# Sorted-slot experts: gates of four tiles placed sooner, results added to the token rows by accumulating scatters

## The edit

The gate's weights and the tables are loaded in the cross-attention stage; a tile's gates take eight matmuls; the gates and the ranking of tiles 0 to 3 come ahead of those of tiles 4 to 7; weights are converted in another order; one dense item moves from ahead of the slots to behind them; there are six gather buffers, the first three in a table's room, and their gathers do not wait for the last weights. The scratch tensor of the results starts as a copy of the token rows, each scatter adds to it in device memory and is issued after the one before has landed, and the sums are read back straight into the token rows. The core of the diff:

```diff
-CROSS_E, FRONT, BACK = (4, 2, 3), (4, 2, 3, 5, 6), (0, 1, 7)
+CROSS_E, FRONT, BACK = (4, 2, 3), (4, 2, 3, 5), (6, 0, 1, 7)
...
@@ cross_attention, SyncE: the gate's weights and the tables are loaded at its start @@
+            sp.dma_start(top["wg_raw"][:], w_gate).then_inc(top["tab_in"], 16)
+            sp.dma_start(top["bg"][:], b_gate.to_broadcast([P, E])).then_inc(top["tab_in"], 16)
+            sp.dma_start(top["pred"][:], before).then_inc(top["tab_in"], 16)
+            sp.dma_start(top["tab"][:], table).then_inc(top["tab_in"], 16)
+            sp.dma_start(top["mat"][:].rearrange("p n q -> p (n q)"), sums).then_inc(top["tab_in"], 16)
...
-                sp.dma_start(top["xd"][(t - 1) * P:t * P, :], nt2.row(t)).then_inc(top["xd_in"], 16)
+                for rows in (top["xd"], top["yd"]):
+                    sp.dma_start(rows[(t - 1) * P:t * P, :], nt2.row(t)).then_inc(top["xd_in"], 16)
...
@@ cross_attention, ScalarE and VectorE, in its last step @@
+            act.wait_ge(top["tab_in"], 80)
+            nc.scalar.activation(top["wg"][:, :, 0:E], top["wg_raw"][:], ACT.Copy).then_inc(top["wg_hi"], 1)
+                    nc.vector.tensor_tensor(top["wg"][:, :, E:], top["wg_raw"][:], top["wg"][:, :, 0:E].bitcast(F32),
+                                            ALU.subtract).then_inc(top["wg_lo"], 1)
...
@@ experts, buffers @@
-        gathered_x = [raw[:, i, :] for i in range(3)]
+        gathered_x = [flat_places[:, i * D:(i + 1) * D] for i in range(3)] + [raw[:, i, :] for i in range(3)]
+        RX = len(gathered_x)
...
@@ experts, SyncE @@
-            bias_row(5, E, be_in[1])
-            for m in range(2 * C, 3 * C):
-                load(m)
-            bias_row(0, 2, be_in[1])
-            for m in range(3 * C, UNITS):
-                load(m)
-            sp.wait_ge(item_done, NF + NS)
+            for m in range(2 * C, 4 * C):
+                load(m)
+            bias_row(5, E, be_in[1])
+            bias_row(0, 2, be_in[1])
+            for m in range(4 * C, UNITS):
+                load(m)
             for i in range(4):
                 sp.wait_ge(scattered[i], 16 * len(range(i, NS, 4)))
             for g, (a, b) in enumerate(Y_GROUPS):
-                for c in range(2):
-                    sp.dma_start(y_rows[c][:, a:b, :],
-                                 yd[(c * TS + a) * P:(c * TS + b) * P, :].rearrange("(t p) d -> p t d", p=P)
-                                 ).then_inc(y_in[g], 16)
+                sp.dma_start(nt.x_tok[:, (a + 1) * D:(b + 1) * D].rearrange("p (t d) -> p t d", t=b - a),
+                             yd[a * P:b * P, :].rearrange("(t p) d -> p t d", p=P)).then_inc(y_in[g], 16)
...
@@ experts, TensorE: a tile's gates take 8 matmuls instead of 12 @@
+                hi, lo = nt.cols(0, t), nt.cols(1, t)
                 for c in range(C):
-                    last = products(nc, GT[:, t * E:(t + 1) * E], [nt.cols(part, t)[:, c, :] for part in range(2)],
-                                    [a[:, c, :] for a in wg], start=(c == 0), stop=(c == C - 1))
+                    nc.tensor.matmul(GT[:, t * 2 * E:(t + 1) * 2 * E], hi[:, c, :], wg[:, c, :], start=(c == 0), stop=False)
+                    last = nc.tensor.matmul(GT[:, t * 2 * E:t * 2 * E + E], lo[:, c, :], wg[:, c, 0:E], start=False,
+                                            stop=(c == C - 1))
...
+            pe.wait_ge(top["wg_lo"], 1)
+            for t in range(TH):
+                gates(t)
+            for t in LATE:
+                turn_late(t)
             dense(0, FRONT[0])
-            pe.wait_ge(wg_lo, 1)
-            gates(1)
-            turn_late(4)
-            turn_late(5)
-            gates(2)
-            turn_late(6)
-            turn_late(7)
-            gates(3)
-            gates(0)
             for t in LATE:
                 gates(t)
             dense(1, FRONT[1])
-            dense(2, FRONT[2])
...
+            dense(2, FRONT[2])
             pe.wait_ge(hot, 1)
...
+            dense(3, FRONT[3])
             for e in BACK:
...
@@ experts, ScalarE @@
-            act.wait_ge(gated, NT)
-            weights_hi(range(2 * C, 3 * C))
+            act.wait_ge(gated, TH)
+            weights_hi(range(2 * C, 4 * C))
             act.wait_ge(chosen, 1)
             for i in range(2):
                 relu(i, outs[i], share[:, FRONT[i]:FRONT[i] + 1])
-            weights_hi(range(3 * C, UNITS))
+            act.wait_ge(gated, NT)
+            weights_hi(range(4 * C, UNITS))
...
@@ experts, VectorE: choose() and count() take a range of tiles @@
+            choose(range(TH))
             nt.split_lo(dve, LATE, LATE_BANKS)
+            count(range(1, TH))
             weights_lo(0)
+            choose(LATE)
+            count(LATE)
             dve.wait_ge(be_in[0], 16)
             bias_of(0, FRONT[0])
-            choose()
-            count()
-            bias_of(1, FRONT[1])
             number()
             mark()
+            bias_of(1, FRONT[1])
...
             for t in range(TS):
-                dve.wait_ge(y_in[group(t)], 32)
-                dve.wait_ge(y0_added, t + 1)
-                row = nt.row(t + 1)
-                v.tensor_tensor(row, y_rows[1][:, t, :], row, ALU.add).then_inc(y1_added, 1)
-                dve.wait_ge(y1_added, t + 1)
+                dve.wait_ge(y_in[group(t)], 16)
                 nt_out.stats(dve, [t + 1])
...
@@ experts, GpSimd @@
             def gather(s):
-                wait(pool, turned, s - 2)
+                wait(pool, turned, s - RX + 1)
...
             def scatter(s):
                 pool.wait_ge(relu_done, NF + s + 1)
-                nc.gpsimd.indirect_dma_start(yd, bass.IndirectOffsetOnAxis(ap=y_at[:, s:s + 1], axis=0), outs[s % 4], None
-                                             ).then_inc(scattered[s % 4], 16)
+                if s > 0:
+                    pool.wait_ge(scattered[(s - 1) % 4], 16 * ((s - 1) // 4) + 16)
+                nc.gpsimd.indirect_dma_start(yd, bass.IndirectOffsetOnAxis(ap=y_at[:, s:s + 1], axis=0), outs[s % 4], None,
+                                             compute_op=ALU.add).then_inc(scattered[s % 4], 16)
...
+            for s in range(3):
+                gather(s)
             wait_lo(pool, UNITS - 2)
             wait_lo(pool, UNITS - 1)
-            gather(0)
-            gather(1)
-            gather(2)
+            for s in range(3, RX):
+                gather(s)
...
-            for t in range(TS):
-                pool.wait_ge(y_in[group(t)], 32)
-                nc.gpsimd.tensor_tensor(nt.row(t + 1), y_rows[0][:, t, :], nt.row(t + 1), ALU.add).then_inc(y0_added, 1)
```

More of the change, by code:

```diff
@@ L1083, in split_lo, with cross_attention @@
                                          ALU.subtract).then_inc(self.lo, 1)
-def cross_attention(nc, top, nt, nt2, w_q, w_kv, w_d, causal_bias, w_e):
+def cross_attention(nc, top, nt, nt2, w_q, w_kv, w_d, causal_bias, w_e, w_gate, b_gate, before, table, sums):
     with ExitStack() as ctx:
@@ L1534, in step @@
                 if not more:
+                    dve.wait_ge(top["wg_hi"], 1)
+                    nc.vector.tensor_tensor(top["wg"][:, :, E:], top["wg_raw"][:], top["wg"][:, :, 0:E].bitcast(F32),
+                                            ALU.subtract).then_inc(top["wg_lo"], 1)
                     nt2.invert(dve, EARLY)
@@ L1616, with experts @@
 TABLE = {"tiles": TS, "starts": NS + 1, "nth": NS, "places": P, "rows": 2 * TS, "dest": 2 * TS, "spare": NS}
-def experts(nc, top, nt, nt_out, w_gate, b_gate, w_e, b_e, before, table, sums, out):
+def experts(nc, top, nt, nt_out, w_e, b_e, out):
     with ExitStack() as ctx:
@@ L1637, in experts @@
         flat = top["room"]
-        y_rows = [r[:, 2 * EW:2 * EW + TS * D].bitcast(F32).rearrange("p (t d) -> p t d", t=TS) for r in top["room"]]
         xs = [a[:] for a in top["wkv"]]
-        gathered_x = [raw[:, i, :] for i in range(3)]
         pre = [top["v_cols"][:], raw[:, 5, :]]
         outs = [raw[:, i, :] for i in (6, 7, 3, 4)]
-        wg_raw = sb("wg_raw", [P, C, E])
-        wg = split("wg", [P, C, E])
-        bg = sb("bg", [P, E])
+        wg, bg, pred, tab, mat = [top[name] for name in ("wg", "bg", "pred", "tab", "mat")]
         be = sb("be", [P, E * D])
-        pred = sb("pred", [P, E, E])
-        tab = sb("tab", [P, sum(TABLE.values())])
-        mat = sb("sums", [P, 2, P])
         logits, rank = sb("logits", [P, NT, E]), sb("rank", [P, NT, E])
@@ L1696, in experts @@
         we_hi, we_lo, we_lo_dve = sem("e_we_hi"), sem("e_we_lo"), sem("e_we_lo_dve")
-        g_in, be_in, tab_in = sem("g_in"), [sem("be_in0"), sem("be_in1")], sem("tab_in")
-        wg_hi, wg_lo = sem("wg_hi"), sem("wg_lo")
+        be_in = [sem("be_in0"), sem("be_in1")]
         gated, chosen, counted, numbered = sem("gated"), sem("chosen"), sem("counted"), sem("numbered")
         hot, listed, rows_listed, experts_listed = sem("hot"), sem("listed"), sem("rows_listed"), sem("experts_listed")
-        gathered = [sem(f"gathered{i}") for i in range(3)]
```

(125 more changed lines are left out.)

## The computation

```python
logits = x @ W_gate + b_gate                    # 8 experts
_, top_idx = jax.lax.top_k(logits, 2)
y_all = relu(einsum('bsd,edh->bseh', x, W_e) + b_e)
y = take_along_axis(y_all, top_idx[..., None], axis=2)
ffn = y.mean(axis=2)
out = _layernorm(x + ffn)
```

## Baseline

| what | value |
| --- | --- |
| time, median of 3 runs (lowest to highest) | 961.5 us (959.0 to 962.22) |
| profiled execution: time, span | 961.46 us, 959.7 us |
| PE busy | 878.4 us (92%) |
| DVE, ACT, POOL busy | 509.5, 415.8, 408.6 us |
| PE busy, granted clock in 780 to 844 us | 47.1 of 64 us, 0.50 to 0.82 |
| PE busy, granted clock in 860 to 920 us | 56.3 of 60 us, 1.00 |
| PE busy in 933 to 960 us | none |

### One profiled run, no edit

One profiled execution on the slowest core, in us unless ns is written; L12 is line 12 of the kernel. 1 busy time (PEld: TensorE's weight loads), 2 busy tenths in 40 slices (PEclk: granted clock), 3 DMA queues, 4 the chain that ended last, 5 costly groups with the idle time before them and its releaser, 6 DMA issues. The chain is left out here.

```text
span 959.7 us, 14117 instructions
## 1 busy us (share of the span) xinstructions
PE 878.4 (92%) x4944; PEld 717.6 (75%) x4944; DVE 509.5 (53%) x882; ACT 415.8 (43%) x775; POOL 408.6 (43%) x403
## 2 busy tenths in 40 slices
PE   7699999998999999999999999999999689589970
PEld 5588887886788888888888888888887579467750
DVE  6988889785433534434443443453443754524327
ACT  5666667844533442443433434345244422233321
POOL 4777778860513313403403402412422614365543
PEclk9799999999999999999999999999999785779995
DMA  9231110311301101101201201201301144334453
GB/s 314 59 122 33 34 34 23 89 24 57 88 23 45 45 23 44 44 22 44 59 6 44 66 0 44 66 0 44 98 0 45 58 135 160 88 111 143 148 182 120
DMA packets 32477, 66.75 MB, mean 70 GB/s; under 512 B 4656, under 2 KB 4912, under 8 KB 32176
## 3 DMA queue, kind: packets, MB, share of 16 engines
q1 hardware_dynamic: 29072, 55.14, 18.6%
q0 software_dynamic: 3360, 11.01, 3.5%
HBM read 52.51 MB, written 9.44 MB: 65 GB/s over the span
## 5 line engine op out<-in xcount | busy, mean ns | idle before, releaser
L66 PE MATMUL cR<-room_hi,room_lo 128*128 128x512 f32 x496 | 195.1, 393 | 1.5 <-DVE k_lo L1458 1.5
L68 PE MATMUL cR<-room_hi 128*128 128x512 f32 x496 | 193.6, 390 | 0.0
L67 PE MATMUL cR<-room_lo,room_hi 128*128 128x512 f32 x496 | 193.5, 390 | 0.0
L1576 POOL TENSOR_TENSOR room_lo<-raw,room_hi 128x512 fp32r<-128x512 f32 x60 | 75.7, 1296 | 119.2 <-ACT room_hi L1354 119.2
L1581 POOL TENSOR_TENSOR c_probs<-c_probs,c_mx 128x1024 f32<-128x1024 f32 x16 | 30.5, 1909 | 194.7 <-DVE c_mx L1497 194.7
L1458 DVE TENSOR_TENSOR room_lo<-cR,room_hi 128x512 fp32r<-128x512 f32 x60 | 41.5, 691 | 128.2 <-ACT room_hi L1360 128.2
L66 PEld LDWEIGHTS cR<-room_hi,room_lo 128*128 128x128 f32 x496 | 93.4, 188 | 21.0 <-issue 1.9
L68 PEld LDWEIGHTS cR<-room_hi 128*128 128x128 f32 x496 | 93.4, 188 | 19.5
L67 PEld LDWEIGHTS cR<-room_lo,room_hi 128*128 128x128 f32 x496 | 93.5, 188 | 18.8
L1360 ACT ACTIVATE room_hi<-cR 128x512 fp32r<-128x512 f32 x60 | 35.9, 598 | 131.3 <-PE cR L68 131.3
L1511 DVE TENSOR_TENSOR x_tok<-cR,x_tok 128x512 f32<-128x512 f32 x64 | 44.1, 689 | 43.6 <-PE cR L68 43.3
(11 more groups left out here) (290 smaller groups left out, 2123.5 us busy)
## 6 DMA issues: line engine op xcount, KB each, us to landing
raw<-in_w_q SPq DMA_DIRECT2D x32, 256.0 KB, 2.9
raw<-in_w_d SPq DMA_DIRECT2D x32, 256.0 KB, 2.9
raw<-in_w_e SPq DMA_DIRECT2D x20, 256.0 KB, 4.9
room_hi<-room_hi SPq DMA_DIRECT2D x32, 128.0 KB, 2.3
raw<-in_w_kv SPq DMA_DIRECT2D x16, 256.0 KB, 2.9
raw<-in_w_qkv SPq DMA_DIRECT2D x12, 256.0 KB, 5.2
raw<-in_w_e SPq DMA_DIRECT2D x3, 1024.0 KB, 5.2
x_tok<-in_x_rows SPq DMA_DIRECT2D x1, 2048.0 KB, 11.5
```

The source lines that it names most:

```text
L66: nc.tensor.matmul(out, ll, rh, start=start, stop=False)
L67: nc.tensor.matmul(out, lh, rl, start=False, stop=False)
L68: return nc.tensor.matmul(out, lh, rh, start=False, stop=stop)
L1576: nc.gpsimd.tensor_tensor(dst, raw[:, n, :], hi.bitcast(F32), ALU.subtract).then_inc(w_lo, 1)
```

## Measured

New time over old: 1.0239, so slower.

| what | before | after |
| --- | --- | --- |
| time, median | 961.86 us (959.0 to 962.38, 4 runs) | 984.0 us (982.07 to 986.86, 4 runs) |
| ratio to before | 1 | 1.0239, 95% interval 1.0204 to 1.0274 |
| span of the profiled execution | 959.7 us | 980.9 us |
| first scatter starts | 852.69 us | 842.85 us |
| last scatter starts, lands | 923.54, 926.26 us | 954.27, 958.81 us |

The change makes the kernel 2.4% slower. Three stretches tell it: the first scatter is 9.8 us earlier; the 20 steps from the first to the last take 111.4 us instead of 70.9 (+40.6) and the last one lands 1.8 us later after its start; the tail is 11.3 us shorter. The sum, -9.8 + 40.6 + 1.8 - 11.3 = +21.3 us, is the difference of the spans (21.2 us).

What follows compares the result with a forecast made beforehand. The chain of ordered accumulating scatters was taken to bound the expert stage: 21 x 4.2 = 88 us from 837 to 925, plus 24 us of tail, 949 us of span, about 951 us as time; predicted 950 us, range 928 to 975.

Steps and rivals of the forecast that it cites:

- the tail: From the last scatter's landing to the end of the span: 24 us forecast, against 33.4 us before.
- a link: One accumulating scatter in the expert slots, each waiting for the landing of the one before: estimated at 4.2 us.
- What would bound the stage: Expert stage, last fifth of the run: ordered scatters set the pace, 88 us from 837 to 925.
- the head: Expert stage before the slots: 8 to 10 us off weights, 5 to 6 off the gather, slots about 15 sooner.
- The waits for gathers: In the slots, 3.54 us each before, TensorE sometimes waited for gathers; six gather buffers would take those waits away.
- The way to a slowdown: In the slots, an accumulating scatter takes 5.2 us: 21 us more, time 972 us; chance of slower 0.25.

## Looking back

### Why the prediction was wrong

950 us were predicted, 1.2% less than before, and 984.0 were measured, 2.4% more (961.86 before). The main cause of the slowdown is the chain of accumulating scatters: each starts only when the one before has landed, at 5.57 us a link, where TensorE needs 3.16 us a slot. It takes both halves, the accumulating and the wait. Three kernels with the new head and the new readback, each leaving a part of the sums out, show it: plain scatters to two places without a wait gave 935.13 us; accumulating ones to two places without a wait 935.28; plain ones with the wait 942.43; the change itself, accumulating ones with the wait, 984.0. By the ratios to the kernel before, 0.974 without and 1.0239 with the wait, the wait on an accumulate costs 0.050 x 960 = 48 us.

- What would bound the stage: right. It was said that the chain of scatters, and not TensorE, would set the pace and give the head's gain back. The chain that ended last runs through the scatters' landings from 848.5 to 958.8 us.
- The size of a link, which is the step that failed: "my estimate is 4.2 us a link". It measured 5.57. The estimate took the landing of a plain scatter, 2.72 us after its start, and allowed 1.5 us more because the accumulating one reads its destination first. Two things were left out. An accumulating scatter also takes longer to issue: GpSimd's instruction was 1.59 us instead of 0.99. The landing came 4.8 us after its start, 2.1 us later than a plain one; without the 0.6 us of issue that is 1.5 us, as much as was allowed. And a wait on a landing is not free: 0.7 us passed between the landing and the next start, with plain scatters just as with accumulating ones. 20 x (5.57 - 4.2) = 27.4 us, most of the 32 us by which the span (980.9 us) exceeded the forecast of 949.
- The head missed too, by 6 us: the slots were to start 15 us sooner, with the first scatter at 837. It came at 842.85, 9.8 us sooner than before. The 8 to 10 us from earlier weights came: the last low part was ready at 828.2 instead of 838.2, and the first gather started at 828.40 instead of 839.09. The 5 to 6 us from gathering before the weights are there did not come: the gathers no longer wait for the last weights, but GpSimd's own part of the weights still stands ahead of them in its program. Six gather issues in a row, 7.5 us, where there were three before, then stood ahead of the adds that ScalarE's work for the first slots waited for.
- The tail, from the last landing to the end of the span: 24 us were forecast and 22.1 measured, where it was 33.4 before. Right within 2 us.
- The waits for gathers: six buffers instead of three were to take them away. Where scatters did not wait for each other they did, with 3.16 us a slot against 3.54 before and TensorE busy throughout.
- The way to a slowdown was named, with 5.2 us a link and 972 us, but it was given one chance in four, and the link turned out longer still. All else of the change was worth a gain: with plain scatters to two places and the old adding at the end the kernel took 944.34 us, 1.6% faster than before.

The Trainium skill, "DMA: Bandwidth & Descriptors", section "Rules for kernel authors", says that an accumulating DMA reads its destination and writes it later with nothing holding the bytes in between, so one that touches the same bytes has to wait for the other's semaphore. The runs show what obeying it cost here, 5.57 us a link. That additions get lost without the wait was not tried; the run that accumulated without it wrote the two results of a row to separate rows.

The Trainium skill, "Collectives: The Full Stack", section "The bandwidth ceiling: the fold count and why AG ≠ RS ≠ AR", explains for collectives that an add in the DMA engines emits two read descriptors for each chunk where a copy emits one. This case's queue is in line with it, without a doubling: 42 plain indirect DMAs made 3360 packets, 80 each, and with 21 of them accumulating there were 4704, so 144 for each of those, 64 more. That the 64 are the reads of the destination no view shows. The DMA share of the slots rose from 0.45 to 0.83 between plain and accumulating scatters that did not wait.

Two things stay open. One is how the 0.7 us between landing and start divide between the semaphore and GpSimd's sequencer. The other is how many of the 20 waits the sums need: two slots of the same expert never hold the same row, as a row chooses two different experts, and the kernel orders them all the same. A kernel that waits only where the expert changes was not tried.

### What to carry to other kernels

Adding in device memory cost no time here while no accumulate had to wait for another and every engine involved had room for its share: GpSimd, which issues it for 1.59 us instead of 0.99, just kept up with a slot of 3.16 us, and the DMA engines were 0.83 busy. As soon as accumulates must be ordered, the cost of one is its whole latency, from the start of its issue to its landing, and the wait behind it; price that link against the pace of the busiest engine, and count the links, before counting what the adds save at the end. Give conflicting results places of their own; enough work between two accumulates to cover a link should do as well, but was not tried. And when a wait is to be moved forward, look at what stands ahead of it in the same engine's program.

### What the runs showed of the hardware

- An indirect scatter of 128 rows of 2 KB lands 2.7 us after its start, an accumulating one 4.8 to 4.9 us; GpSimd is busy for 0.99 and 1.59 us with it. The GpSimd part grows as well as the time from its end to the landing (1.7 and 3.2 us).
- Accumulates overlap: at one per 3.15 us, each landing after 4.9 us, they cost no time (935.28 us against 935.13 with plain ones), though the DMA engines were 0.83 busy.
- Where GpSimd waits for the landing of a DMA, 0.7 us pass between the landing and the start of its next instruction; between two of its indirect DMAs without such a wait it is 0.30 us.
- Their neighbours are slower: gathers land after 4.2 us (median) beside them, with or without the wait, and after 3.4 to 3.7 us beside plain scatters.
- Without gathers in the queue the links of the changed kernel are a little shorter: (954.27 - 927.36) / 5 = 5.38 us for the last ones, (927.36 - 842.85) / 15 = 5.63 us before. So the gathers account for at most 0.25 us of a link; they are not its cause.
- TensorE's granted clock was 1.00 (2.4 GHz) from 860 to 920 us before, where TensorE was busy 56.3 of 60 us. In the changed kernel it went back and forth between that level and the half one (1.2 GHz): its mean was 0.86 from 872 to 902 and 0.82 from 902 to 927 us, where TensorE was busy 21.6 of 30 and 21.3 of 25 us. It was 1.00 again from 927 us to the last matmul at 942 us, and 0.50 from 945 us on, where TensorE had no work. The half level cost nothing in the slots, as the scatters did not wait for TensorE.
